# Scan inputs loaded in the stage before, and the first chunk's diag(B) on VectorE

## The edit

The buffers for the scan's constants, dt input and B are allocated around both programs. The project program's load queue brings in the five constants after its own loads, and, once chunk 0 of `projected` is stored, the dt input and B of the first chunk. ScalarE's 64 operations for the first `b_diag` go; VectorE makes it with eight products of 128 x 512 elements, four before `make_dt` and four after `make_u`. Later chunks are as before.

```diff
+def load_decay_inputs(nc, sp, s, f, projected, c, par):
+    sp.dma_start(f.dt_in[0:RANK, par, :], projected[0:RANK, bass.ds(c * T, T)]).then_inc(s["dt_in"], 16)
+    with nc.allow_non_contiguous_dma(reason="rows of B to columns"):
+        for lane in range(2):
+            for a in range(NB):
+                first = c * T + lane * (T // 2) + a * LANES
+                sp.dma_start(f.b_time[lane * LANES:(lane + 1) * LANES, par, a, :],
+                             projected[RANK:RANK + S, bass.ds(first, LANES)]
+                             .rearrange("n p -> p n")).then_inc(s["b_time"], 16)
 ...
 # project, sync engine
             load_groups(sp, s, xh, src)
+            sp.dma_start(f.ident[:, :], consts[:, C_IDENT:C_IDENT + P]).then_inc(scan["const"], 16)
+            sp.dma_start(f.chan[:, :, :], channels).then_inc(scan["const"], 16)
+            sp.dma_start(f.wdt[:, :, :], w_dt).then_inc(scan["const"], 16)
+            sp.dma_start(f.keep[:, :], keep).then_inc(scan["const"], 16)
+            sp.dma_start(f.lane_mask[:, :], consts[:, C_LANE:C_LANE + LANES]).then_inc(scan["const"], 16)
+            sp.wait_ge(s["sent"], 32)
+            load_decay_inputs(nc, sp, scan, f, projected, 0, 0)
 ...
 # scan, sync engine
-            sp.dma_start(ident[:, :], consts[:, C_IDENT:C_IDENT + P]).then_inc(s["const"], 16)
-            sp.dma_start(chan[:, :, :], channels).then_inc(s["const"], 16)
-            sp.dma_start(wdt[:, :, :], w_dt).then_inc(s["const"], 16)
-            load_chunk(0, 0, 0)
-            sp.dma_start(keep_sb[:, :], keep).then_inc(s["const"], 16)
-            sp.dma_start(lane_mask[:, :], consts[:, C_LANE:C_LANE + LANES]).then_inc(s["const"], 16)
             load(0, 0)
             for piece in range(1, 1 + S // C_PIECE):
                 load_chunk(0, 0, piece)
 ...
 # scan, ScalarE
-            act.wait_ge(s["b_time"], B_LOADS)
-            for k in range(DIAGS):
-                p, a, e = k // (2 * NB), k // 2 % NB, k % 2
-                A.activation(b_diag[:, 0, p, a, :, e], lane_mask[:, :], ACT.Copy,
-                             scale=b_time[:, 0, a, 2 * p + e:2 * p + e + 1]).then_inc(s["b_diag"], 1)
-                if k == 2 * NB - 1:
-                    copy_turned_u(0, 0)
-                    make_xn_d(0, 0)
-                    act.wait_ge(s["a_pos"], 1)
+            copy_turned_u(0, 0)
+            make_xn_d(0, 0)
+            act.wait_ge(s["a_pos"], 1)
 ...
 # scan, VectorE
+            def first_diags(p):
+                shape = [P, NB, LANES, 2]
+                V.tensor_tensor(b_diag[:, 0, p, :, :, :], bcast(lane_mask[:, :].unsqueeze(1).unsqueeze(3), shape),
+                                bcast(b_time[:, 0, :, 2 * p:2 * p + 2].unsqueeze(2), shape),
+                                ALU.mult).then_inc(s["b_diag"], 2 * NB)
+            dve.wait_ge(s["const"], 80)
+            dve.wait_ge(s["b_time"], B_LOADS)
+            for p in range(COUPLES // 2):
+                first_diags(p)
             make_dt(0, 0)
             make_u(0, 0)
+            for p in range(COUPLES // 2, COUPLES):
+                first_diags(p)
```

More of the change, by code:

```diff
@@ L920, with __init__, project_program @@
                "setup", "sink", "bn", "stat", "ve", "pow", "row"]
-def project_program(nc, tag, s, src, normed, projected, consts, w_proj):
+class ScanInputs:
+    def __init__(self, m):
+        self.ident = m.sb("ident", [P, P])
+        self.keep = m.sb("keep", [P, CHUNKS // 2])
+        self.lane_mask = m.sb("lane_mask", [P, LANES])
+        self.b_time = m.sb("b_time", [P, 2, NB, S])
+        self.dt_in = m.sb("dt_in", [RANK + 1, 2, T])
+        self.wdt = m.sb("wdt", [RANK + 1, DT, P])
+        self.chan = m.sb("chan", [P, DT, C_CHAN])
+def load_decay_inputs(nc, sp, s, f, projected, c, par):
[7 more added lines that the diff above has]
+                             .rearrange("n p -> p n")).then_inc(s["b_time"], 16)
+def project_program(nc, tag, s, src, normed, projected, consts, w_proj, scan, f, channels, w_dt, keep):
     with ExitStack() as ctx:
@@ L1068, with scan_program @@
 DIAG_PLACES = (0, 1, 3, 5, 12)
-def scan_program(nc, tag, s, x_in, normed, projected, x_out, consts, channels, w_dt, keep):
+def scan_program(nc, tag, s, x_in, normed, projected, x_out, f):
     with ExitStack() as ctx:
@@ L1081, in scan_program @@
         V, A, PE, POOL = nc.vector, nc.scalar, nc.tensor, nc.gpsimd
-        ident = m.sb("ident", [P, P])
-        keep_sb = m.sb("keep", [P, CHUNKS // 2])
+        ident, keep_sb, lane_mask, b_time = f.ident, f.keep, f.lane_mask, f.b_time
+        dt_in, wdt, chan = f.dt_in, f.wdt, f.chan
         keep_now = m.sb("keep_now", [P, 1])
         c_bc = m.sb("c_bc", [P, 2, S, T])
-        lane_mask = m.sb("lane_mask", [P, LANES])
-        b_time = m.sb("b_time", [P, 2, NB, S])
         b_diag = m.sb("b_diag", [P, 2, COUPLES, NB, LANES, 2])
-        dt_in = m.sb("dt_in", [RANK + 1, 2, T])
-        wdt = m.sb("wdt", [RANK + 1, DT, P])
-        chan = m.sb("chan", [P, DT, C_CHAN])
         a_pos = m.sb("a_pos", [P, DT, S])
@@ L1156, in load_chunk @@
                 if piece == 0:
[L1157 to L1165, removed]
+                    load_decay_inputs(nc, sp, s, f, projected, c, par)
                 else:
@@ L1523, in build @@
         ffn_program(nc, "ffn1", ffn1, x, x1, consts, w_logit, base, gate, w_branch)
-        project_program(nc, "project", project, x1, normed, projected, consts, w_proj)
-        scan_program(nc, "scan", scan, x1, normed, projected, x2, consts, channels, w_dt, keep)
+        with ExitStack() as shared:
+            f = ScanInputs(Memory(nc, shared, "scan"))
+            project_program(nc, "project", project, x1, normed, projected, consts, w_proj, scan, f, channels, w_dt, keep)
+            scan_program(nc, "scan", scan, x1, normed, projected, x2, f)
         ffn_program(nc, "ffn2", ffn2, x2, out, consts, w_logit, base, gate, w_branch)
```

## The computation

```
x = x + 0.5 * ffn(layernorm(x))
x = x + attn(layernorm(x))      # the selective scan below
x = x + 0.5 * ffn(layernorm(x))

A  = -exp(A_log)                                   # [2048, 16]
xp = x @ x_proj_w.T                                # 64 dt columns, 16 of B, 16 of C
dt = softplus(dt_in @ dt_proj_w.T + dt_proj_b)
h  = exp(dt * A) * h + dt * B * x                  # one token after another, 16 states a channel
y  = sum over the states of h * C, + D * x
```

## Where the time went without the edit

| what | value |
|---|---|
| median of 3 | 4168.17 us (4163.22 to 4168.25) |
| profiled execution: its own time / span | 4167.82 / 4166.0 us |
| busy share: PE, DVE, ACT, POOL | 82%, 83%, 60%, 64% |
| scan's first load issued | 842.01 us |
| scan's B loads of the first chunk being issued (8) | 844.00 to 861.32 us |
| window 842 to 870 us: DMA share, GB/s | 0.36, 46 |
| window 870 to 894 us: DMA share, GB/s | 0.82, 175 |
| window 1500 to 3500 us: DVE, POOL, PE busy | 1970.07, 1895.84, 1852.82 us |

### Its profile

The page is one execution under the profiler, slowest core; times in us unless marked ns, Lnnn a source line. Parts: engine busy times, 40 slices in busy tenths (PEclk is TensorE's granted clock), DMA queues, the critical chain, the costliest instruction groups (busy, mean ns, idle before and its releaser), DMA issues. The chain is left out here.

```text
span 4166.0 us, 101471 instructions
## 1 busy us (share of the span) xinstructions
PE 3403.9 (82%) x32920; PEld 2501.9 (60%) x32920; DVE 3472.4 (83%) x5527; ACT 2506.6 (60%) x4962; POOL 2671.5 (64%) x2449
## 2 busy tenths in 40 slices
PE   9128857959998998998998998999999999840788
PEld 7002224537777777777777777777777777630222
DVE  7879217049999999999999999999999999688850
ACT  6114437757776776776776776777677666530444
POOL 0001110039998999998999999999999999200111
PEclk9559888979999999999999999999999999875889
DMA  8107469542112212212312211221221111640555
GB/s 322 57 21 222 102 184 362 215 80 70 50 38 62 60 40 62 60 40 51 70 39 48 64 50 41 64 55 38 63 59 39 39 39 37 226 158 0 173 131 142
DMA packets 362395, 382.75 MB, mean 92 GB/s; under 512 B 80781, under 2 KB 212493, under 8 KB 361613
## 3 DMA queue, kind: packets, MB, share of 16 engines
q1 hardware_dynamic: 240078, 240.94, 20.0%
q10 hardware_dynamic: 121856, 135.82, 11.6%
HBM read 240.91 MB, written 135.79 MB: 90 GB/s over the span
## 5 line engine op out<-in xcount | busy, mean ns | idle before, releaser
L1421 POOL TENSOR_TENSOR scan_ch<-scan_hs,scan_c_bc 128x512 f32<-128x512 f32 x2048 | 2531.7, 1277 | 288.4 <-DVE scan_hs L1382 227.9
L1382 DVE TENSOR_TENSOR_SCAN scan_hs<-scan_decay,scan_h_last,scan_bx 128x512 f32<-128x512 f32 x2048 | 2438.3, 1259 | 28.0 <-ACT scan_decay L1248 18.0
L1248 ACT ACTIVATE scan_decay<-scan_neg_dt,scan_a_pos 128x512 f32<-128x512 f32 x2048 | 1394.3, 711 | 5.5 <-DVE scan_hs L1382 5.5
L1463 PE MATMUL scan_bx<-scan_b_diag,scan_u_time 64*128 64x128 f32 x16384 | 1199.5, 286 | 198.6 <-DVE scan_hs L1382 191.0
L1463 PEld LDWEIGHTS scan_bx<-scan_b_diag,scan_u_time 64*128 64x128 f32 x16384 | 1003.6, 189 | 399.2 <-DVE scan_hs L1382 319.5
L1482 PE MATMUL scan_acc<-scan_ident,scan_ch 128*128 128x128 f32 x8192 | 1190.6, 282 | 5.0 <-POOL scan_ch L1421 2.2
L1482 PEld LDWEIGHTS scan_acc<-scan_ident,scan_ch 128*128 128x128 f32 x8192 | 884.8, 141 | 246.8 <-POOL scan_ch L1421 73.0
L461 POOL TENSOR_TENSOR ffn_pre_blk<-ffn_const,ffn_ms 128x128 f32<-128x128 f32 x64 | 27.6, 434 | 632.4 <-DVE ffn_ms_off L901 376.6
L1218 ACT ACTIVATE scan_ln1p<-scan_work 128x512 f32<-128x512 f32 x128 | 76.7, 599 | 309.5 <-PE scan_work L1440 309.5
L590 PE MATMUL ffn_yp<-ffn_wb,ffn_xpT 128*128 128x512 f32 x512 | 250.6, 635 | 0.0
L554 PE MATMUL ffn_turned<-ffn_hoff,ffn_const 128*128 128x256 f32 x8 | 4.8, 707 | 293.6 <-DVEq L885 293.6
(11 more groups left out here) (170 smaller groups left out, 3507.2 us busy)
## 6 DMA issues: line engine op xcount, KB each, us to landing
ffn_xh<-x_dram SPq DMA_DIRECT2D x32, 1024.0 KB, 5.9
x<-ffn_mixed_rows ACTq DMA_DIRECT2D x128, 256.0 KB, 3.9
project_xh<-x SPq DMA_DIRECT2D x32, 1024.0 KB, 7.4
normed<-project_xT ACTq DMA_DIRECT2D x8, 4096.0 KB, 15.4
scan_xn<-normed SPq DMA_DIRECT2D x128, 256.0 KB, 4.0
scan_x_blk<-x SPq DMA_DIRECT2D x128, 256.0 KB, 3.4
scan_c_bc<-projected SPq DMA_DIRECT2D x32, 1024.0 KB, 9.6
x<-scan_o_sb ACTq DMA_DIRECT2D x128, 256.0 KB, 3.9
```

The lines of the kernel that those rows point to most:

```text
L1248: A.activation(decay[:, n % RSLOTS, :], neg_dt[:, j % 2, :], ACT.Exp, scale=a_pos[:, j % DT, n:n + 1]).then_inc(s["decay"], 1)
L1382: V.tensor_tensor_scan(hs[:, n % HSLOTS, :], decay[:, n % RSLOTS, :], bx[n // 2 % 2][:, n % 2::2], h_last[:, j % DT, n:n + 1], ALU.mult, A ...
L1421: POOL.tensor_tensor(ch[:, n % GSLOTS, :], hs[:, n % HSLOTS, :], c_bc[:, par, n, :], ALU.mult).then_inc(s["scaled"], 1)
L1463: mm = PE.matmul(bx[p % 2][:, first:first + P], u_time[rows, j % 2, a, :], b_diag[rows, par, p, a, :, :].rearrange("p t e -> p (t e)"), st ...
```

## Forecast, written ahead of the run

C's landing was to gate the scan's start and VectorE each later step; of a first scan 39 us earlier, 30.5 us were kept off the time before, giving 4137 us, range 4126 to 4147.

## Timing with the edit

The edit saved 0.62% of the run time.

| | before | after |
|---|---|---|
| median | 4167.61 us (4163.22 to 4168.25, 4 runs) | 4140.91 us (4136.98 to 4144.64, 4 runs) |
| profiled span | 4166.0 us | 4142.8 us |

The ratio is 0.9938, interval 0.9921 to 0.9955: 26.7 us less. A second, larger set of the same pair (12 runs of the kernel after, 23 of the kernel before) gave 4144.87 against 4163.0 us, ratio 0.9957 (0.9944 to 0.997), 18 us less. Both intervals are clear of no change; the two sets disagree by 9 us on the size, and these runs can't tell it more closely.

A forecast was written before the change was run, and what follows sets the result against it.

The forecast's parts named there:

- The first state scan starts 39 us earlier: Between projection and scan: first product near 843.8 instead of 870.27, first state scan near 854.5 instead of 893.61.
- Not all of that arrives, as C gates GpSimd: Scan start: GpSimd also needs C, which is issued some 24.5 us earlier and lands near 873.
- VectorE runs its eight state slots, then stands until GpSimd's first product ends; 30.5 us are kept: First chunk: about 11.5 us of VectorE work, then waiting until about 874.5; equals an unhindered start at 863.
- Only GpSimd was taken to wait for C: Scan start: C's landing was claimed to gate GpSimd, which began at 897.36 before; no other wait for C was named.
- The shift survives to the end: Steady scan steps: VectorE bounds each, 16 x 1.259 us plus 2.1 us against GpSimd's 16 x 1.277, keeping the shift.
- The small B packets beside the projection's stores, or a new rhythm of the two engines, might cost more than the gain: Projection or 128 scan steps: the only way to be slower; 0.4 us a step gives 4188 us; slower has chance 0.02.

## Looking back

### Why the prediction was right in its direction and range, and where its sum missed

The kernel took 4140.91 us where 4137 were predicted and 4167.61 measured before: 26.7 us less by the first set of runs, 18 by a second. The main cause of the gain is that the first chunk's C is issued right after the scan stage begins (842.78 us instead of 867.90), because the constants, dt input and B are no longer issued ahead of it. GpSimd's first product came 30.2 us after the scan's first memset instead of 55.2, and the seventh state scan 35.9 instead of 60.9. With the early loads alone the seventh scan came after 35.8 us and the kernel took 4136.96 us, against 4158.84 of the kernel before in the same set; with the VectorE products alone it came after 59.5 us, and the kernel took 4167.0 us, no gain.

- *The first state scan starts 39 us earlier.* Right: 852.30 instead of 893.61, 41.3 us. The terms held: first product at 842.82 (843.8 forecast), four VectorE products in 2.50 us (about 0.7 each forecast), and ScalarE's diagonals gone (2.01 and 13.45 us).
- *Not all of that arrives, as C gates GpSimd.* Right, and the reason that 41 us became 25.9 at the seventh scan. C landed at 871.47 (near 873 forecast). With C's buffer filled in place of loaded the seventh scan came 19.7 us after the memset and the scan stage was 16.1 us shorter than after the change; with the same amount of C loaded once more ahead of it the kernel took 4172.42 us against 4144.87, and the whole gain was gone.
- *VectorE runs its eight state slots, then stands until GpSimd's first product ends; 30.5 us are kept.* This step failed, and with it the term was mis-sized. VectorE ran six. TensorE had made the inputs of six states when it came, in its order, to the first sum, stood there 16.23 us for GpSimd, did two sums (2.35 us) and then the next inputs (2.08 us); the seventh scan started 5.7 us after GpSimd. About 0.9 of these, an estimate, is TensorE's clock. TensorE had been busy for 0.56 us of the 16 between 856 and 872; from 872.5 to 877.2 us its granted clock was 0.50 (1.2 GHz) and the 16 input products took 2.08 us. The next 16 took 1.16, with 0.90 granted from 877.2 to 880 us. The sum had let the ninth scan start as soon as GpSimd's first product ended, at 874.5, as if the first scan had come at 863 without any wait behind it. The seventh scan would then be near 872.5, as it came 9.5 us behind the first one before. It came at 877.19, although C landed 1.5 us sooner than forecast. Kept were 25.9 us there, where the sum had 30.5. The list of slots was not the whole list of what lets VectorE run ahead.
- *Only GpSimd was taken to wait for C.* Left out was that the next tile's xn is issued behind C and lands with it: VectorE's u of the second tile waited 11.93 us for it, to 871.97. In the kernel after it costs nothing, as the inputs of the seventh state come later still. When GpSimd waited for C in four pieces, it started 12.4 us after the memset; then this wait, 11.95 us, stood alone and held the seventh scan at 31.6 us.
- *The shift survives to the end.* It did to within what traces tell: at the first scan of the second chunk 24.9 us are left. From the seventh scan to the last it took 2656.6 us before and 2659.0 after, and 2657.4 to 2662.5 in the other traces.
- *The small B packets beside the projection's stores, or a new rhythm of the two engines, might cost more than the gain.* Neither did. From the first load of x by the projection to the scan's first memset it took 245.8 us before, 243.7 after, and 238.8 to 244.9 in the other kernels with the early loads.

C's load of 4 x 1024 KB took 28.7 us from its first issue to its landing, and the DMA engines moved 178 GB/s in that window, 0.87 busy. The Trainium skill, DMA: Bandwidth & Descriptors, section Specifications, gives a fabric ceiling of 435 GB/s; an estimate by it is 9.6 us, with C landed near 852 and no gate at all. The trace stays far below this ceiling: this broadcast load took three times as long, and a sum has to go by the measured time.

The eight loads of B, 4 KB each, occupied the issuing queue for 17.32 us before, in front of the lane mask and of C, while three constants of 64 to 520 KB were issued in 0.35 to 0.45 us each. The Trainium skill's page DMA: Bandwidth & Descriptors, section Rules for kernel authors, says that a non-contiguous last dimension lowers to one descriptor per element. The trace agrees by its packets: from 831 to 900 us the kernel after moved 8576 packets under 512 B, and the eight loads of B in that window have 8 x 64 x 16 = 8192 elements. In the projection the first chunk's eight took the queue 26.5 us, beside the stores, but they were issued by 763.1 us, 78 us ahead of the scan.

The early loads alone gained 21.9 us in their set, and both parts together 26.7 and 18 in two others, so the part on VectorE adds nothing that the runs can tell while C gates; the traces have the seventh scan at the same place with it and without it (35.9 and 35.8 us). Not settled are the 8 us by which the kernel with that part alone came out above before.

### What to carry to other kernels

When a prologue is shortened, list everything that the first steps of every engine wait for, with its landing time, large transfers first: the gain ends where the next of them lands. Here that was a 4 MB broadcast, and how much of the shift is kept depends on the scan at which the engine stops. Three things can stop it: its free slots, the data of the next tile in the same queue, and what an in-order engine has put in front of its next product. An operation moved off an engine ahead of such a wait brings nothing until the wait is moved too.

### What the runs showed of the hardware

Two kernels with the same code up to the scan reached its first memset 10 us apart, the kernel before at 842.16 us and the kernel with the VectorE products alone at 832.10. Their windows (us; busy us and count of PE, PEld, DVE, ACT, POOL; granted clock, DMA share, GB/s), first of the kernel before:

```profile
0.00:500.00 500.00, 289.25 (x2489) 151.34 (x2500) 371.63 (x1427) 172.45 (x345) 50.85 (x143) 0.78 0.46 145
500.00:830.00 330.00, 252.42 (x1428) 131.50 (x1397) 96.57 (x239) 205.34 (x344) 23.22 (x63) 0.89 0.73 245
```

and with the VectorE products alone

```profile
0.00:500.00 500.00, 289.42 (x2514) 150.97 (x2515) 371.84 (x1427) 175.15 (x351) 52.28 (x148) 0.80 0.47 146
500.00:830.00 330.00, 252.46 (x1403) 128.98 (x1401) 96.41 (x239) 203.23 (x341) 22.05 (x58) 0.91 0.74 249
```

The granted clock of TensorE is 0.80 and 0.91 in the quicker one, 0.78 and 0.89 in the other. That the clock is the cause is not shown. The kernel with C filled in place of loaded had 0.78 and 0.88 in the same windows, no more than the slower one, and reached its memset at 836.11 us, 6 us sooner than that one. Such differences, of 10 us at one place in the kernel, are as large as half the gain of this change, and may be why one set of runs says 27 us and another 18.
